# Empty slots left out of adding transfers, gate and up weights in one tile, and a reordered front part

## The diff under test

The output loses its scratch rows; the adds use the index of the gathers (empty slots beyond the last row) with a bounds check, and the arithmetic for the second index goes. Gate and up weights share a tile `wGU` and a DRAM tensor `kept_gu`: for the visits one gather and for the experts one store take the place of two. The gathers of unit 10 are issued in unit 7 and not in unit 8. In the front part the normalized tiles have four buffers for two; the transposes of the bases come after the first tile's; products, reduced keys and queries, and query products come one to three tiles later than before, and the loops run on past the last tile.

```diff
-    out_h = nc.dram_tensor("out", [T + MAIN_T * 128, D], F32, kind="ExternalOutput")
+    out_h = nc.dram_tensor("out", [T, D], F32, kind="ExternalOutput")
...
-    hi_t = [at(f"hi_t{b}", [128, D], BF16, 110592 + 2048 * b) for b in range(2)]
+    hi_t = [at(f"hi_t{b}", [128, D], BF16, (110592, 112640, 176128, 178176)[b]) for b in range(4)]
...
-    wG = [at(f"wG{b}", [128, NC8 * FE], BF16, 81920 * b) for b in range(2)]
-    wU = [at(f"wU{b}", [128, NC8 * FE], BF16, 81920 * b + 22528) for b in range(2)]
+    wGU = [at(f"wGU{b}", [128, 2 * NC8 * FE], BF16, 81920 * b) for b in range(2)]
...
+                elif m == 0:
+                    g.indirect_dma_start(
+                        wGU[b][:, :], None, kept_gu[:, :],
+                        bass.IndirectOffsetOnAxis(ap=idxWG[:, u - E:u - E + 1].bitcast(U32), axis=0),
+                        bounds_check=last_kept, oob_is_err=False).then_inc(wgu_in[b], 16)
...
-                if u + 2 < NUNIT:
+                if u + 2 < NUNIT and u != E:
                     gathers(u + 2)
+                if u == E - 1:
+                    gathers(E + 2)
...
                     g.indirect_dma_start(
                         out_h[:, :],
-                        bass.IndirectOffsetOnAxis(ap=idxS[:, a:a + 1].bitcast(U32), axis=0),
-                        y[a % YN][:, :], None, compute_op=ALU.add).then_inc(y_sent[a % YN], 16)
+                        bass.IndirectOffsetOnAxis(ap=idxG[:, a:a + 1].bitcast(U32), axis=0),
+                        y[a % YN][:, :], None, bounds_check=last_row, oob_is_err=False,
+                        compute_op=ALU.add).then_inc(y_sent[a % YN], 16)
...
+            for i in range(NT + 4):
+                if i < NT:
...
+                    C.up("loT", i)
+                    mm.then_inc(pe_done, 1)
+                if i == 0:
+                    bases()
+                if 1 <= i <= NT:
                     logits(i - 1)
-            logits(NT - 1)
+                if i == 5:
+                    products()
+                if i == 6:
+                    out_weights()
+                for tg in range(NTG):
+                    if i == 4 * tg + 4:
+                        reduced(tg)
+                    if i == 4 * tg + 6:
+                        queries(tg, 0)
+                        queries(tg, 1)
+                    if i == 4 * tg + 7:
+                        queries(tg, 2)
+                        queries(tg, 3)
```

More of the change, by code:

```diff
@@ L152, in build_once @@
     sw_down_h = nc.dram_tensor("sw_down", [2 * FE, D], F32, kind="ExternalInput")
-    out_h = nc.dram_tensor("out", [T + MAIN_T * 128, D], F32, kind="ExternalOutput")
+    out_h = nc.dram_tensor("out", [T, D], F32, kind="ExternalOutput")
     xn_h = nc.dram_tensor("xn", [T, D], BF16, kind="Internal")
-    kept = [nc.dram_tensor(f"kept_{n}", [OV * 128, NC8 * FE], BF16, kind="Internal") for n in "gud"]
+    kept_gu = nc.dram_tensor("kept_gu", [OV * 128, 2 * NC8 * FE], BF16, kind="Internal")
+    kept_d = nc.dram_tensor("kept_d", [OV * 128, NFM * D], BF16, kind="Internal")
     base = (nc.sbuf_base + 31) // 32 * 32
@@ L278, in build_once, with gu_count @@
     hT = at("hT", [128, NFM * 1024], BF16, 182272)
+    def gu_count(u):
+        return 32 * (u // 2 + 1) if u < E else 16 * E + 16 * ((u - E) // 2 + 1)
     def xTu(u):
@@ L340, in build_once @@
         x_in = [sem(f"x_in{b}") for b in range(4)]
-        xn_sent = [sem(f"xn_sent{b}") for b in range(2)]
+        xn_sent = [sem(f"xn_sent{b}") for b in range(4)]
         gu_in = [sem(f"gu_in{b}") for b in range(3)]
@@ L364, in sync @@
                     e.wait_ge(act_done, M["act", "hi", j])
-                    e.dma_start(xn_h[j * 128:(j + 1) * 128, :], hi_t[j % 2][:, :]
-                                ).then_inc(xn_sent[j % 2], 16)
+                    e.dma_start(xn_h[j * 128:(j + 1) * 128, :], hi_t[j % 4][:, :]
+                                ).then_inc(xn_sent[j % 4], 16)
             for j in range(NT - 3, NT):
                 e.wait_ge(act_done, M["act", "hi", j])
-                e.dma_start(xn_h[j * 128:(j + 1) * 128, :], hi_t[j % 2][:, :]
-                            ).then_inc(xn_sent[j % 2], 16)
+                e.dma_start(xn_h[j * 128:(j + 1) * 128, :], hi_t[j % 4][:, :]
+                            ).then_inc(xn_sent[j % 4], 16)
             e.wait_ge(vec_done, M["vec", "const"])
-            for n, h in enumerate(kept):
+            for n, (h, w) in enumerate(((kept_gu, 0), (kept_gu, NC8 * FE), (kept_d, 0))):
                 for q in range(OV):
                     e.wait_ge(pe_done, M["pe", "sc", 8 * (n * OV + q)])
-                    e.dma_start(h[q * 128:(q + 1) * 128, :].rearrange("p (c j) -> p c j", j=352),
-                                bass.AP(zeros, 0, [[352, 128], [0, NC8 * FE // 352], [1, 352]])
-                                ).then_inc(kept_clear, 16)
+                    e.dma_start(h[q * 128:(q + 1) * 128, w:w + NC8 * FE].rearrange(
+                        "p (c j) -> p c j", j=352),
+                        bass.AP(zeros, 0, [[352, 128], [0, NC8 * FE // 352], [1, 352]])
+                    ).then_inc(kept_clear, 16)
             for i in range(2):
@@ L468, in gpsimd, with load_w @@
                         ).then_inc(dw_in, 16)
-            def load_gu(u):
+            def load_w(u, m):
                 b = u % 2
+                n = NC8 * FE
                 if u < E:
[L473 to L482, removed]
+                    g.dma_start(wGU[b][:, m * n:(m + 1) * n],
+                                (w_gate_h, w_up_h)[m][u].rearrange("(p c) f -> p (c f)", c=NC8)
+                                ).then_inc(wgu_in[b], 16)
+                elif m == 0:
[3 more added lines that the diff above has]
+                        bounds_check=last_kept, oob_is_err=False).then_inc(wgu_in[b], 16)
             def load_d(u):
@@ L490, in load_d @@
                     g.indirect_dma_start(
-                        wD[:, :], None, kept[2][:, :],
+                        wD[:, :], None, kept_d[:, :],
                         bass.IndirectOffsetOnAxis(ap=idxWG[:, u - E:u - E + 1].bitcast(U32),
@@ L499, in keep @@
                 where = bass.IndirectOffsetOnAxis(ap=idxO[:, u:u + 1].bitcast(U32), axis=0)
-                g.wait_ge(wgu_in[b], 32 * (u // 2 + 1))
+                g.wait_ge(wgu_in[b], gu_count(u))
                 g.wait_ge(kept_clear, 16 * 3 * OV)
[L502 to L505, removed]
+                g.indirect_dma_start(kept_gu[:, :], where, wGU[b][:, :], None,
+                                     bounds_check=last_kept, oob_is_err=False
+                                     ).then_inc(gu_kept[b], 16)
                 g.wait_ge(wd_in, 16 * (u + 1))
-                g.indirect_dma_start(kept[2][:, :], where, wD[:, :], None,
+                g.indirect_dma_start(kept_d[:, :], where, wD[:, :], None,
                                      bounds_check=last_kept, oob_is_err=False).then_inc(d_kept, 16)
@@ L524, in gpsimd @@
             g.wait_ge(pool_done, M["pool", "xg_clear"])
-            g.wait_ge(xn_sent[0], 16 * NT // 2)
-            g.wait_ge(xn_sent[1], 16 * NT // 2)
+            for b in range(4):
+                g.wait_ge(xn_sent[b], 16 * NT // 4)
             gathers(0)
             g.wait_ge(pe_done, M["pe", "item", ("U", NFS - 1, 3)])
-            load_gu(0)
+            load_w(0, 0)
+            load_w(0, 1)
             gathers(1)
@@ L619, in vector, with router_weights @@
[L619 to L625, removed]
+            def router_weights():
+                v.wait_ge(basis_in, 16 * 5)
+                C.up()
+                v.tensor_copy(gw_h[:], gw_f[:]).then_inc(vec_done, 1)
+                own()
+                C.up()
+                v.tensor_tensor(gw_r[:], gw_f[:], gw_h[:], ALU.subtract).then_inc(vec_done, 1)
+                own()
+                C.up("gw")
+                v.tensor_copy(gw_l[:], gw_r[:]).then_inc(vec_done, 1)
@@ new lines, in bases @@
+            def bases():
+                v.wait_ge(pe_done, M["pe", "basT"])
+                q = q_A[0][:, :].bitcast(BF16)
+                own()
+                C.up()
+                v.tensor_copy(basq[:, :], q[:, 0:256]).then_inc(vec_done, 1)
+                for r in range(4):
+                    C.up()
+                    v.tensor_copy(bask4.ap().rearrange("p (c r h) -> p c r h", c=NC8, r=4)[:, :, r, :],
+                                  q[:, 256:512].rearrange("p (c h) -> p c h", c=NC8)
+                                  ).then_inc(vec_done, 1)
+                C.up()
+                v.tensor_copy(basvg.ap().rearrange("p (c j) -> p c j", j=48)[:, :, 0:32],
+                              q[:, 512:768].rearrange("p (c h) -> p c h", c=NC8)
+                              ).then_inc(vec_done, 1)
+                C.up()
+                v.tensor_copy(basoT[:, :], q[:, 768:1024]).then_inc(vec_done, 1)
+                v.wait_ge(pe_done, M["pe", "gwT"])
+                C.up("gwT")
```

(213 more changed lines are left out.)

116 lines of the change are left out of this document (9 added, 107 removed).

## The program it belongs to

```python
xn = _layernorm(x)                       # x: (8, 2048, 1024) f32
# attention, 16 heads of 64; every projection has rank 32:
def holo_linear(x, basis, phase, amp):
    resonance = jnp.einsum('bli,hi->blh', x, basis)          # basis (32, 1024)
    return jnp.einsum('blh,oh->blo', resonance, amp * jnp.cos(phase))
attn = softmax(q @ k.T * scale); out = holo_linear(attn @ v, ...)
# ffn: 8 experts of 1408, the best 2 of each token, and a shared one of 2816
scores = jax.nn.softmax(xn @ gate_w.T); topk_w, topk_i = jax.lax.top_k(scores, 2)
topk_w = topk_w / (topk_w.sum(-1, keepdims=True) + 1e-20) * 2.5
g = silu(xn @ w_gate[e]) * (xn @ w_up[e])                    # (1024, 1408) each
y = sum_e combine[:, e] * (g @ w_down[e])
ffn = y + _swiglu_mlp(xn, sw_gate, sw_up, sw_down)
return x + attention(xn) + ffn
```

## Where the time went without the edit

| | |
|---|---|
| median of 3 runs | 1765.89 us (1758.7 to 1773.76) |
| profiled execution | 1753.52 us; span of the slowest core 1752.0 us |
| busy: TensorE, ScalarE, VectorE, GpSimd | 1437.8, 879.0, 614.1, 370.1 us |
| GpSimd's queue | 148.73 MB, 54.7% of 16 engines' span |
| chain: TensorE, transfers, VectorE, ScalarE | 70%, 8%, 8%, 7% |
| chain: the adds `out<-y,idxS` | 7% |

### Its profile

The page is one execution under the profiler, slowest core; times in us unless marked ns, Lnnn a source line. Parts: engine busy times, 40 slices in busy tenths (PEclk is TensorE's granted clock), DMA queues, the critical chain, the costliest instruction groups (busy, mean ns, idle before and its releaser), DMA issues.

```text
span 1752.0 us, 31906 instructions; the slowest of 8 cores (1708.1 to 1752.0 us)
## 1 busy us (share of the span) xinstructions
PE 1437.8 (82%) x11870; PEld 660.1 (38%) x11970; DVE 614.1 (35%) x1134; ACT 879.0 (50%) x807; POOL 370.1 (21%) x317
## 2 busy tenths in 40 slices
PE   1465888877899999999999799989698798979652
PEld 1232222222233333333333454545354454545452
DVE  5653454655422123333322132222223231323243
ACT  2554776756777667776763242423233242423353
POOL 3451000000100000004000223233233323231453
PEclk9866999989999999999999999989899999989755
DMA  5462784946891114444083398999999999995655
GB/s 133 104 144 79 157 181 95 177 109 138 164 143 61 62 60 49 50 49 74 1 150 103 87 175 142 169 167 173 168 187 159 182 161 177 159 168 79 97 96 100
DMA packets 152661, 215.79 MB, mean 123 GB/s; under 512 B 21559, under 2 KB 115767, under 8 KB 150464
## 3 DMA queue, kind: packets, MB, share of 16 engines
q0 software_dynamic: 85632, 148.73, 54.7%
q1 hardware_dynamic: 58560, 63.97, 12.6%
q10 hardware_dynamic: 8320, 1.05, 0.4%
HBM read 270.04 MB, written 158.33 MB: 245 GB/s over the span
## 4 chain that ended last, share of the span: by engine, by line
PE 70%; DMA 8%; DVE 8%; ACT 7%; issue 5%; POOL 1%; another core or an unknown queue 1%; DVEq 0%; POOLq 0%; ACTq 0%; SPq 0%
PE p_f L1547 16%; PE p_sc L1684 13%; PE p_f L1576 9%; DMA out<-y,idxS 7%; PE p_sc L1593 5%; PE p_pv L1607 4%; ACT Pt L1358 4%; PE p_pv L1684 4%; PE p_sm L1684 3%; PE p_f L1715 3%; PE p_sm L1611 3%; PE p_f L1650 3%; PE p_sc L1715 2%; PE p_pv L1715 1%; PE p_sm L1715 1%
## 5 line engine op out<-in xcount | busy, mean ns | idle before, releaser
L1358 ACT ACTIVATE Pt<-p_sc,bias 128x2048 bf16<-128x2048 f32 x256 | 503.5, 1967 | 210.5 <-PE p_sc L1593 210.5
L1547 PE MATMUL p_f<-xnT,gring 128*128 128x512 bf16 x1408 | 343.2, 389 | 12.1 <-DVE accT L992 6.0
L1547 PEld LDWEIGHTS p_f<-xnT,gring 128*128 128x128 bf16 x1408 | 126.7, 99 | 185.0 <-issue 62.2
L1684 PE MATMUL p_sc<-xT,wG 128*128 128x0 bf16 x1216 | 150.8, 257 | 34.6 <-issue 12.0
L566 POOL DMA_INDIRECT out<-y,idxS x80 | 125.3, 1566 | 242.8 <-ACT y L1395 114.8
L1266 DVE TENSOR_TENSOR hT<-sg,p_sc 128x512 bf16<-128x512 bf16 x152 | 104.5, 688 | 196.8 <-PE p_sc L1684 112.9
L1576 PE MATMUL p_f<-Dw,hS 128*128 128x512 bf16 x704 | 167.1, 383 | 0.2
L1384 ACT ACTIVATE sg<-p_sc 128x512 bf16<-128x512 f32 x152 | 90.0, 597 | 136.1 <-PE p_sc L1684 127.8
L515 POOL DMA_INDIRECT xg<-xn,idxG x80 | 80.9, 1012 | 339.1 <-PE p_f L1650 325.3
L1684 PE MATMUL p_sc<-xT,wU 128*128 128x0 bf16 x1216 | 141.6, 248 | 4.8 <-issue 4.8
L1593 PE MATMUL p_sc<-A,rk 32*128 32x512 bf16 x1024 | 102.0, 387 | 47.9 <-ACT Pt L1358 45.1
(11 more groups left out here) (268 smaller groups left out, 1580.6 us busy)
## 6 DMA issues: line engine op xcount, KB each, us to landing
wG<-w_gate POOLq DMA_DIRECT2D x8, 2816.0 KB
wU<-w_up POOLq DMA_DIRECT2D x8, 2816.0 KB
wD<-w_down POOLq DMA_DIRECT2D x8, 2816.0 KB
gring<-sw_gate POOLq DMA_DIRECT2D x22, 512.0 KB, 6.8
gring<-sw_up POOLq DMA_DIRECT2D x22, 512.0 KB, 9.4
kept_g<-zeros SPq DMA_DIRECT2D x4, 2816.0 KB, 11.5
kept_u<-zeros SPq DMA_DIRECT2D x4, 2816.0 KB, 13.4
kept_d<-zeros SPq DMA_DIRECT2D x4, 2816.0 KB, 12.9
```

The lines of the kernel that those rows point to most:

```text
L1358: s.activation(Pt[st % 2][:, :], p_sc[:, :], AF.Exp, scale=0.125, bias=bias[:]).then_inc(act_done, 1)
L1547: mm = t.matmul(p_f[m][:, :], gring[k % 3][:, w0:w0 + 128], xnT[:, kc * T + tg * 512: kc * T + tg * 512 + 512], start=(kc == 0), stop=(kc ...
L1684: mm = t.matmul(pb[m].shape_from_register(sh_blk[blk]), w[b][:, c * FE + cf * 128: c * FE + cf * 128 + 128], xTu(u)[:, x0:x0 + 512].shape_ ...
```

## Forecast, written ahead of the run

The prediction took transfers to set the expert stage's pace, with TensorE near to being the limit after the change. It summed 77 + 30 + 22 = 129 us off 1765.89 us, about 1637 us, range 1590 to 1688 us.

## Measured

Run time went down by 4.0%.

The changed kernel takes 1692.87 us (median of 4 runs, 1689.99 to 1694.96); the kernel before, in the same comparison, 1762.3 us. The ratio is 0.9596, 95% interval 0.9544 to 0.9648. The forecast was 1637 us with a range of 1590 to 1688: the direction held, the size did not. In some executions the cores of one die ran longer at a lower granted clock; the ratios leave such executions out.

A forecast was written before the change was run, and what follows sets the result against it.

The forecast's parts named there:

- What bounds the expert stage before: Expert stage: transfers set the pace, with DMA at 1.03 of its time and 167 GB/s from 1088 to 1176 us.
- The transfer time saved: Expert stage: about half of each expert's 8 adding transfers left out, 2.1 MB, 12.6 us at 167 GB/s.
- What of it reaches the end: Expert stage: TensorE comes near to being the limit, so 11 us for each of seven boundaries, 77 us.
- The visits: Four nearly empty visits behind the experts: dependent steps stay, the last 2 MB, 13 us, no longer trail; 30 us.
- The front part: Front part: reduced and query products spread over later tiles, four normalized buffers remove waits on stores; 22 us of 40.
- The way to the slower side: Expert stage, visits unchanged if empty slots cost full transfer time; front loop 20 us more: 1786 us; slower by over 1%: 0.02.

## Review

### Why the forecast was wrong in size

The change made the kernel faster by leaving out the adds of empty slots and by reordering the front part. With the skipping put into the kernel before by itself, the eight experts take 613.1 us, with the whole change 612.9 us, before the change 642.1 us and with everything but the skipping 645.7 us (means of 8 cores); that last kernel took 1735.87 us against 1692.87 us. The main reason that the gain is half of what was forecast is that TensorE stands close behind the transfers in the expert stage and takes over as its main limit: on one core it was busy 573 of the stage's 644 us before, and freeing 108 us of transfer time there shortened the stage by 21.5 us.

- **What bounds the expert stage before: right.** The forecast said that the transfers set the pace. With half of the gate and up products left out of the kernel before, the experts still took 629.3 of 642.1 us, with the DMA share of core 2 at 1.00.
- **The transfer time saved: right.** The forecast took 12.6 us per expert from 2.1 MB at 167 GB/s. Share times length over the eight experts of core 2 fell from 625 us (0.97 of 644.4) to 517 us (0.83 of 622.9): 108 us, 13.5 us per expert.
- **What of it reaches the end: wrong, and this is the step that failed.** The forecast said that TensorE "comes near to being the limit" and still counted 11 us for each of seven boundaries, 77 us. The mean gain over the cores is 29.2 us, 3.7 us per expert, and no core gained more than 53.9 us. On core 2 TensorE was busy 572.68 of 644.4 us, so it was idle for 71.7 us in the whole stage, less than the 77 us asked for. The forecast's own stretch said as much: TensorE busy 79.30 of 88 us, about the length of one expert, leaves 8.7 us, less than the 11 us counted. Nor is all idle time to be had: with every add sent out of bounds, 25.0 us of idle time remain (599.9 less 574.89 us). That kernel's stage was 44.5 us shorter than before on that core; the skipping, which leaves half of the adds, won 21.5 us there. The waits for adds on the chain, up to 21.73 us each, were a poor measure of what could be won: on the slowest core before they add up to 115 us, but TensorE was idle for 73.2 us only.
- **That TensorE's work hides most of the rest is shown from both sides.** Dropping the other half of the adds as well brought only 11.8 us more in the experts (612.9 to 601.1 us), while halving the gate and up products of the changed kernel brought 45.1 us (to 567.8 us), against 12.8 us in the kernel before. With the products cut, the skipping was worth 61.5 us. The transfers are not out of the way altogether after the change: three waits of 6.83 to 10.12 us for adds remain on the slowest core's chain.
- **The visits: too large by half.** The forecast took 30 us from the four nearly empty visits and the end. The end behind the last visit, where the last adds trailed, gave 10.0 us (30.8 to 20.8 us), near the 13 us counted for it; those 13 us took 2 MB at 167 GB/s, though the kernel before moved 95 to 100 GB/s there, by which it would be some 21 us. From the first to the last visit the mean fell by 6.3 us (65.1 to 58.8 us), less than the cores of one execution lie apart, so the means do not tell what gave it: with the skipping alone they rose to 68.0 us, with all but the skipping they fell to 60.7 us. The shortest core of each kernel tells more: 57.1 us before and 56.8 us with all but the skipping, 52.3 us after and 51.9 us with the skipping alone, so about 5 us come from the skipping. With it the chain's waits for the stored down weights, some 8 to 9.5 us each, are gone on every core; what follows in their place on the slowest core are VectorE's products, the time between instructions and TensorE's short products, at clock 0.50 and with DMA at 0.03 of its time. Why some cores take up to 35 us longer is open: with the skipping alone the slowest core spends 24.4% of its visits' chain waiting for something that the profile cannot name, core 7 of the same execution none.
- **The front part: right in size.** Forecast 22 us, measured 21.4 us (164.8 to 143.4 us to the first exponential), and 21.5 us with all but the skipping. The 22 us were an estimate, about half of 40 us of exposed products, and the new order and the four buffers were not tried apart, so that it came out so closely is in part luck. Attention did not give it back (832.8 and 835.1 us).
- **The way to the slower side did not come about.** It had an empty slot cost as much transfer time as a written one. An empty slot still sends a packet (6144 more under 512 B, as many as there are empty slots), but the visits' DMA share of 0.03 shows how little such packets cost. Nor did the new front loop cost time.

Two sentences of the Trainium skill stand beside this. "Perfetto Trace Analysis", section "Identifying the Most-Contended Engine", says that the matmul busy share is not a good measure of how close TensorE is to its roofline; no run here measures that distance, but as a bound on what relief from the transfers can bring the busy time held, since on core 2 it moved only between 573 and 584 us over the kernels with full products. "DMA: Bandwidth & Descriptors", section "Two DMAs through the same engine are not ordered", says that descriptors of one queue on one engine start in order; the waits of up to 30.29 us for adds that are issued behind the next unit's weights, in the changed kernel with half of the gate and up products, fit that but do not test it: no run here put the adds on another queue.

### What to carry to other kernels

Before counting what relief from one limit brings, take the idle time of the next engine over the whole stage, not the wait on the chain: as long as that engine's work takes the same time, no relief can give more. Here 71.7 us of idle time stood against a forecast of 77 us and a gain of 21.5 us on the same core. When two limits lie as close as here (TensorE busy 573 of 644 us, DMA at 0.97), cutting each in turn, in both kernels, shows in four numbers which one holds and what the other would be worth. In the nearly empty visits the saved bytes shortened the tail that nothing hides by 10 us and took away the waits for weights, but other dependent steps followed in their place, and about 5 us were left of that. Before a mean over cores is put down to one part of a change, look at how far the cores lie apart.

### What the runs showed that was not expected

- A slot out of bounds costs GpSimd nothing less: an add's issue takes 1.56 us in the median on core 2 with every slot written, with the empty ones out of bounds, and with all of them out of bounds. Its packet stays too, under 512 B: 6144 more such packets with the empty slots left out, and 4096 more again with the full ones out as well (30070 against 25974).
- With a good quarter of TensorE's busy time taken out of the expert stage of the kernel before (572.68 to 419.98 us on core 2), the granted clock there was 0.81 and not 0.94, and the gate and up products that were left took 133 ns each in place of 125. In the changed kernel the clock fell from 0.95 to 0.85; its down products took 191 us in all both times.
- The bytes saved agree with the slots: 25.14 MB (215.79 less 190.65) against 25.17 MB for 6144 rows of 4 KB.
